# Seeding the layer norms' 1/sqrt from ScalarE's logarithm and exponential in a cross-attention and FFN kernel

**Profiler page.** The page is one execution under the profiler, slowest core; times in us unless marked ns, Lnnn a source line. Parts: engine busy times, 40 slices in busy tenths (PEclk is TensorE's granted clock), DMA queues, the critical chain, the costliest instruction groups (busy, mean ns, idle before and its releaser), DMA issues.

```text
span 574.4 us, 16084 instructions
## 1 busy us (share of the span) xinstructions
PE 505.4 (88%) x7018; PEld 440.8 (77%) x7018; DVE 438.4 (76%) x1077; ACT 230.6 (40%) x478; POOL 139.3 (24%) x115
## 2 busy tenths in 40 slices
PE   3978788899989998999989998999899999869857
PEld 3976677779877888778977887778887998658746
DVE  3767776878987898788877889779877886696753
ACT  1542345345532553346324562255424553442311
POOL 0057020433120704060302503070404322140010
PEclk9997989999999999999989999999989999987997
DMA  6910020011010200120010100020010001000000
GB/s 201 339 38 3 1 74 2 2 39 38 2 39 1 76 1 3 38 75 2 2 39 12 64 2 22 18 75 2 2 38 2 1 3 39 1 2 1 33 6 37
DMA packets 12637, 19.78 MB, mean 34 GB/s; under 512 B 3540, under 2 KB 3540, under 8 KB 12568
## 3 DMA queue, kind: packets, MB, share of 16 engines
q1 hardware_dynamic: 9384, 12.47, 6.5%
q10 hardware_dynamic: 3184, 6.29, 3.1%
HBM read 14.57 MB, written 4.19 MB: 33 GB/s over the span
## 4 chain that ended last, share of the span: by engine, by line
PE 64%; DVE 23%; ACT 7%; DMA 3%; issue 2%; SPq 0%; DVEq 0%
PE fill L976 37%; PE s_exp L1163 8%; PE o_ps L1104 4%; PE s_exp L1160 3%; PE o_ps L1111 3%; DVE top L905 3%; ACT prob L595 3%; DVE v_blk L729 3%; DVE half_vr L639 2%; DVE rden L851 2%; PE turn L1142 2%; DVE rstd L641 2%; DMA bcol<-in_L_xattn_bv_dram 2%; PE fill L1064 2%; DVE st L618 2%
## 5 line engine op out<-in xcount | busy, mean ns | idle before, releaser
L595 ACT ACTIVATE prob<-s_exp 128x1024 f32<-128x1024 f32 x64 | 65.8, 1029 | 193.5 <-PE s_exp L1163 193.5
L411 POOL TENSOR_TENSOR k_top<-qk,chan_mask 128x1024 fp32r<-128x1024 f32 x32 | 60.7, 1895 | 210.4 <-ACT qk L501 176.3
L905 DVE TENSOR_REDUCE top<-s_max 128x16 f32<-128x1024 f32 x64 | 77.9, 1216 | 18.0 <-PE s_max L1126 17.6
L1163 PE MATMUL s_exp<-qk_masked 64*128 64x128 f32 x1024 | 73.4, 284 | 0.0
L451 POOL TENSOR_TENSOR x_y<-x_y,bf_row 128x512 f32<-128x512 f32 x16 | 20.1, 1282 | 200.6 <-DVE x_y L805 200.6
L1163 PEld LDWEIGHTS s_exp<-qk_masked 64*128 64x128 f32 x1024 | 64.7, 194 | 0.0
L851 DVE RECIPROCAL rden<-o_ps 128x128 f32<-128x128 f32 x64 | 61.3, 958 | 3.7 <-PE o_ps L1111 1.7
L501 ACT ACTIVATE qk<-fill,bqk 128x256 f32<-128x256 f32 x64 | 28.5, 471 | 69.5 <-PE fill L976 69.5
L566 ACT ACTIVATE qk_masked<-qk,chan_mask 128x256 f32<-128x256 f32 x124 | 55.6, 500 | 0.0
L1104 PE MATMUL o_ps<-prob,ones 128*32 128x128 f32 x1024 | 41.7, 281 | 5.1 <-ACT prob L595 3.8
L1111 PE MATMUL o_ps<-prob,v_blk 128*32 128x64 f32 x2048 | 40.8, 220 | 0.0
(11 more groups left out here) (181 smaller groups left out, 1251.6 us busy)
## 6 DMA issues: line engine op xcount, KB each, us to landing
c_in<-in_ctx_dram SPq DMA_DIRECT2D x7, 512.0 KB, 3.6
x_in<-in_x_dram SPq DMA_DIRECT2D x7, 512.0 KB, 3.5
out_dram<-x_y SPq DMA_DIRECT2D x7, 512.0 KB, 2.8
qk<-in_L_xattn_Wk_dram ACTq DMA_DIRECT2D x1, 1024.0 KB, 5.5
qk_masked<-in_L_xattn_Wq_dram ACTq DMA_DIRECT2D x1, 1024.0 KB, 7.7
v_blk<-in_L_xattn_Wv_dram ACTq DMA_DIRECT2D x1, 1024.0 KB, 12.1
hT_xbo<-in_L_xattn_Wo_dram ACTq DMA_DIRECT2D x1, 1024.0 KB, 14.6
x_y<-in_L_ffn_W_dram ACTq DMA_DIRECT2D x1, 1024.0 KB, 19.0
```

Source lines behind the costliest of these rows:

```text
L411: nc.gpsimd.tensor_tensor(k_top[b % 2][:], k_sb[par][:, :, toks].unsqueeze(2).broadcast_to([P, KC, M, S]), chan_mask[:].unsqueeze(1).unsqu ...
L595: nc.scalar.activation(prob[:].rearrange("p a b c n -> p (a b c n)"), s_exp[:].rearrange("p a b c n -> p (a b c n)"), ACT.Exp, scale=SCALE)\
L905: nc.vector.tensor_reduce(top[:, :, 0:2 * M], s_max[:].rearrange("p r k m s -> p r (k m) s"), AX.X, ALU.max)\
L1163: last = mm(s_exp[:, r, kbl, mp, :], k_chan[b % 2][rows, kb, 2 * mp:2 * mp + 2].rearrange("p m s -> p (m s)"), q_par[b % 2][rows, kb].rear ...
```

**Timings so far.**

- Time, median of 3: 573.83 us (573.62 to 576.66)
- The profiled execution: 576.17 us, span 574.4 us
- TensorE busy: 505.4 us (88%)
- VectorE busy: 438.4 us (76%)
- ScalarE busy: 230.6 us (40%)
- GpSimd busy: 139.3 us (24%)
- Chain that ended last, by engine: PE 64%, DVE 23%, ACT 7%, DMA 3%, issue 2%
- Mean granted clock of TensorE: 0.967

**Task.**

```python
def _layernorm(x, eps=1e-05):
    m = jnp.mean(x, axis=-1, keepdims=True)
    v = jnp.var(x, axis=-1, keepdims=True)
    return (x - m) / jnp.sqrt(v + eps)

# x, ctx: (32, 64, 512); 16 heads, 4 channels m, dk = 8
def xattn(q, k, v, Wq, bq, Wk, bk, Wv, bv, interference, amp, Wo, bo):
    qh, kh, vh = proj(q, Wq, bq), proj(k, Wk, bk), proj(v, Wv, bv)
    qh, kh, vh = (t + 0.1 * amp[0] * jnp.einsum('bhsdi,hij->bhsdj', t, interference) for t in (qh, kh, vh))
    scores = jnp.einsum('bhqdm,bhkdm->bhqkm', qh, kh) / math.sqrt(dk)
    weights = jax.nn.softmax(scores, axis=3)
    out = jnp.einsum('bhqkm,bhkdm->bhqdm', weights, vh)
    return rows_of(out) @ Wo.T + bo

def ffn(h, W, b, A, B, gate_w, gate_b):
    # h W^T + b, plus a LoRA product whose rank (8, 16, 32 or 64) the gate's top score picks per token
    ...

x = x + xattn(_layernorm(x), ctx, ctx, ...)
x = x + ffn(_layernorm(x), ...)
```

**Patch.** Both norms' 1/sqrt(variance + eps) took twelve operations of VectorE: add eps, an integer shift, an integer subtraction for the first guess, and three Newton steps of three operations. ScalarE now computes ln(variance + eps) and exp(-0.5 of it), and VectorE makes one Newton step of four operations behind it. ScalarE's table with both functions is loaded by hand, as its first instruction and ahead of the weights' transfers that its queue issues. The seeds stand in ScalarE's order at the start of units 3 and 6 (and unit 1 of the first iteration), at the end of unit 6 in the last one, and ahead of the fills `k0` and `h1` in the pieces before and behind.

```diff
--- before.py
+++ after.py
@@ -34,9 +34,7 @@
 P = 128
 RANKS = (8, 16, 32, 64)
 LN_EPS = 1e-5
-RSQRT_GUESS = float(0x5F3759DF)
-NEWTON = 3
-NEWTON_STEPS = 3 * NEWTON + 2
+NEWTON_STEPS = 3
 
 
 def xattn_ffn(nc, x, ctx, wq, bq, wk, bk, wv, bv, inter, amp, wo, bo, wf, bf, la, lb, gw, gb, out):
@@ -226,7 +224,8 @@
         k_top = [sb(f"k_top{i}", [P, KC, M, S], F32R) for i in range(2)]
         st = sb("st", [P, 2, TT, 6])
         mv = sb("mv", [P, 2, TT, 2])
-        var = sb("var", [P, 2, TT])
+        eps = sb("eps", [P, 1])
+        log_var = sb("log_var", [P, 2, TT])
         rstd = sb("rstd", [P, 2, TT])
         half_vr2 = sb("half_vr2", [P, 2, TT])
         top = sb("top", [P, 2, P // 2])
@@ -292,6 +291,9 @@
         stats_done = [sem(f"stats_done{i}") for i in range(2)]
         stats_seen = sem("stats_seen")
         aggr_done = [sem(f"aggr_done{i}") for i in range(2)]
+        eps_made = sem("eps_made")
+        log_var_done = [sem(f"log_var_done{i}") for i in range(2)]
+        rstd_seeded = [sem(f"rstd_seeded{i}") for i in range(2)]
         newton_step = [sem(f"newton_step{i}") for i in range(2)]
         rstd_done = [sem(f"rstd_done{i}") for i in range(2)]
         normed = [sem(f"normed{i}") for i in range(2)]
@@ -396,6 +398,7 @@
             pool.wait_ge(ident_zeroed, 1)
             nc.gpsimd.affine_select(out=ident[:], in_=ident[:], compare_op=ALU.not_equal, fill=1.0, base=0,
                                     pattern=[[-1, P]], channel_multiplier=1).then_inc(ident_made, 1)
+            nc.gpsimd.memset(eps[:], LN_EPS).then_inc(eps_made, 1)
             nc.gpsimd.memset(top[:], 0.0).then_inc(tiles_zeroed, 1)
             nc.gpsimd.memset(pick[:], 0.0).then_inc(tiles_zeroed, 1)
             nc.gpsimd.memset(ones[:], 0.0).then_inc(tiles_zeroed, 1)
@@ -472,6 +475,7 @@
 
         @block.scalar
         def _(act):
+            nc.scalar.preload_act_table_set("natural_log_exp_and_others")
             for n, w in (("k", wk), ("q", wq), ("v", wv), ("o", wo), ("f", wf)):
                 if n == "q":
                     act.wait_ge(inter_loaded, 16 * (HB + 1))
@@ -479,6 +483,16 @@
                 elif n == "v":
                     act.dma_start(x_sb[:], x_t[0]).then_inc(x_loaded, 16)
                 act.dma_start(raw[n], w.rearrange("(c p) n -> p c n", p=P)).then_inc(w_loaded[n], 16)
+
+            def seed_rstd(which, n, tiles=range(TT), before=0):
+
+                js = slice(tiles[0], tiles[-1] + 1)
+                act.wait_ge(aggr_done[which], n * TT + (tiles[-1] + 1))
+                nc.scalar.activation(log_var[:, which, js], mv[:, which, js, 1], ACT.Ln, bias=eps[:, 0:1])\
+                    .then_inc(log_var_done[which], 1)
+                act.wait_ge(log_var_done[which], n + (before + 1))
+                nc.scalar.activation(rstd[:, which, js], log_var[:, which, js], ACT.Exp, scale=-0.5)\
+                    .then_inc(rstd_seeded[which], 1)
 
             def evac(it, name, body):
                 act.wait_ge(fill_done, it.done(name))
@@ -539,6 +553,8 @@
             for name in BEFORE.names:
                 if name == "k0":
                     weight_his(1, "q")
+                    act.wait_ge(eps_made, 1)
+                    seed_rstd(0, 0)
                     act.wait_ge(bank_drained[BEFORE.bank("bq")], BEFORE.drained("bq"))
                 elif name == "ag":
                     weight_his(2, "v")
@@ -586,9 +602,20 @@
                 if parts[-1] == M + 1:
                     last.then_inc(masked, 1)
 
+            def seeds(it, u):
+
+                g = it.g
+                if u == 3 and it.post:
+                    seed_rstd(1, g - 1)
+                elif it is ZERO and u == 1:
+                    seed_rstd(0, g + 1)
+                elif it.prep and u == 6 and g + 2 < NG:
+                    seed_rstd(0, g + 2)
+
             def iteration(it):
                 g = it.g
                 for u in range(UG):
+                    seeds(it, u)
                     for name in it.slots[0][u] + it.slots[1][u]:
                         do_fill(it, name)
                     act.wait_ge(shifted_done, g * UG + (u + 1))
@@ -600,10 +627,14 @@
                         pu = (u - 1) % UG
                         turn_out(g * UG + u, pu % 2, pu // 2)
                     masks(it, u)
+                    if it is FINAL and u == 6:
+                        seed_rstd(1, g, (0,))
 
             run_groups(iteration)
             turn_out(NG * UG, 1, BG - 1)
             for name in AFTER.names:
+                if name == "h1":
+                    seed_rstd(1, AFTER.g - 1, (1,), 1)
                 do_fill(AFTER, name)
 
 
@@ -625,24 +656,16 @@
                 dve.wait_ge(aggr_done[which], n * TT + (tiles[-1] + 1))
 
                 js = slice(tiles[0], tiles[-1] + 1)
-                v, r, t = var[:, which, js], rstd[:, which, js], half_vr2[:, which, js]
-                step, count = newton_step[which], n * NEWTON_STEPS + before * NEWTON_STEPS
-                nc.vector.tensor_scalar(v, mv[:, which, js, 1], LN_EPS, None, ALU.add).then_inc(step, 1)
+                v, r, t = mv[:, which, js, 1], rstd[:, which, js], half_vr2[:, which, js]
+                step, count = newton_step[which], (n + before) * NEWTON_STEPS
+                dve.wait_ge(rstd_seeded[which], n + (before + 1))
+                nc.vector.tensor_tensor(t, r, r, ALU.mult).then_inc(step, 1)
                 dve.wait_ge(step, count + 1)
-                nc.vector.tensor_scalar(t.bitcast(I32), v.bitcast(I32), 1, None, ALU.logical_shift_right).then_inc(step, 1)
+                nc.vector.scalar_tensor_tensor(t, v, LN_EPS, t, ALU.add, ALU.mult).then_inc(step, 1)
                 dve.wait_ge(step, count + 2)
-                nc.vector.tensor_scalar(r.bitcast(I32), t.bitcast(I32), -1.0, RSQRT_GUESS, ALU.mult, ALU.add).then_inc(step, 1)
+                nc.vector.tensor_scalar(t, t, -0.5, 1.5, ALU.mult, ALU.add).then_inc(step, 1)
                 dve.wait_ge(step, count + 3)
-                for k in range(NEWTON):
-                    nc.vector.tensor_tensor(t, r, r, ALU.mult).then_inc(step, 1)
-                    dve.wait_ge(step, count + (3 * k + 4))
-                    nc.vector.scalar_tensor_tensor(t, t, -0.5, v, ALU.mult, ALU.mult).then_inc(step, 1)
-                    dve.wait_ge(step, count + (3 * k + 5))
-                    last = nc.vector.scalar_tensor_tensor(r, t, 1.5, r, ALU.add, ALU.mult)
-                    if k < NEWTON - 1:
-                        last.then_inc(step, 1)
-                        dve.wait_ge(step, count + (3 * k + 6))
-                last.then_inc(rstd_done[which], 1)
+                nc.vector.tensor_tensor(r, r, t, ALU.mult).then_inc(rstd_done[which], 1)
 
             def ln_apply(which, n, src, dst, tiles=BOTH, before=0):
                 dve.wait_ge(rstd_done[which], n + (before + 1))
```

**Effect.** Change in run time: -3.1%.

The changed kernel takes 556.62 us (median; 555.9 to 557.54) against 573.89 us (573.62 to 576.66) before: ratio 0.9687, 95% interval 0.9658 to 0.9717, or 17.3 us less. The forecast was 562 us with a range of 558.5 to 567.5, so the kernel is faster as forecast, by more than forecast.

The account below looks back on a forecast made before the run. The prediction took TensorE, busy 88% of the span, to bound the kernel. Terms of -9.5 - 3 - 1.5 + 1 = -13 us, with 1 us given back for moved stalls, led to 562 us, between 558.5 and 567.5.

Parts of the forecast that it names:

- Unit 7's wait goes whole in five groups, 9.5 us: TensorE's wait for the transpose of the maxima behind unit 6: all of it goes, 1.9 us in each of five groups.
- The prediction named one operation that stood blocked: End of unit 6: one of VectorE's twelve small operations takes 1.75 us instead of 0.16 while GpSimd works on its tiles.
- 1 us given back for stalls that move: Stalls that move to other operations of VectorE: 1 us of the gain is given back.
- a ScalarE that is idle when the seed is due: Unit 6: the seed comes from a ScalarE that is idle then, leaving VectorE four operations, about 0.8 us.
- Two places in and behind the last group, 1.5 us each: Eight operations (1.6 us) and perhaps a stall go, the hop over ScalarE costs about 0.5 us: 1.5 us gained at each.
- The table load costs 1 us at the start: The 1.28 us load moves ahead of the first weight's transfer on ScalarE's queue, counted as 1 us lost.
- The rival, tables that change between logarithm and exponential: ScalarE: 34 loads of 1.28 us, 43.5 us, half on the path, ending near 583 us; slower given 0.03.
- The first groups, 1.5 us: The first groups give a gain of about 1.5 us.
- The second norm in the usual groups brought nothing, as forecast: Unit 3 of the usual groups: VectorE's time is not what ends the wait, so nothing comes of it.

**Why the forecast had the direction and most of the places right, and the size too small.**

The main cause is unit 6 of groups 1 to 5. VectorE computed 1/sqrt there with twelve small operations, and GpSimd started its product `k_top` while they ran (a unit is the attention of half the heads of one sequence; a group has eight, 0 to 7). Two of them then stood blocked until GpSimd's two operations ended (1.75 and 0.96 us instead of 0.16 us), the reduction behind them began 2.4 us later for it, and TensorE waited 1.93 us. Four operations end before GpSimd starts. It is not the number of operations as such: with all twelve kept, and only GpSimd held back until they were through, the kernel took 562.79 us instead of 573.94 us, which is 11.2 of the 17.3 us. Nor is it ScalarE: with one Newton step in place of three, all on VectorE (a coarser 1/sqrt), it took 556.13 us.

The Trainium skill states in "SBUF — State Buffer", section "Who interferes with whom", that a VectorE instruction with two SBUF inputs contends with a GpSimd instruction that reads SBUF, and that the later one blocks fully until the first ends. The trace agrees: `half_vr<-half_vr,var` ended at 225.10 us and `k_top` at 225.09 us. The reduction `top`, which reads PSUM, took 1.23 us beside `k_top` in the changed kernel, where its mean over all units is 1.22 us.

Point by point:

1. *Unit 7's wait goes whole in five groups, 9.5 us.* Right. The interval from unit 6's to unit 7's exponential on ScalarE (each unit has one) fell by 1.96 us in three of the groups, and the wait is gone in all five. The prediction named one operation that stood blocked; there were two, of 1.75 and 0.96 us. The stall passed to `oT_lo` (0.95 us instead of 0.28), which cost TensorE nothing.
2. *1 us given back for stalls that move, and a ScalarE that is idle when the seed is due.* The moved stalls cost nothing, but ScalarE was not idle, and about 1.0 us went there: unit 6 takes 0.2 us longer in each of five groups. ScalarE's two seeds stand ahead of its rounding of `xaT`, which comes 3.10 us behind unit 5's exponential instead of 2.67 us. With one Newton step on VectorE and no seeds, unit 6 was as short as before (7.9 us).
3. *Two places in and behind the last group, 1.5 us each.* The waits shrank by 1.4 and 1.0 us: from 3.78 to 2.39 us and from 5.64 to 4.66 us. The piece behind the last group became only 0.7 us shorter. The hop over ScalarE took 0.67 us of VectorE's time each, and the first operation behind it was still blocked for 0.7 us.
4. *TensorE's clock was left out of the sum, without a reason.* This is the step that failed. Behind the wait of 3.78 us in the last group TensorE ran at 0.63, 0.50 and 0.62 of its clock for 12 us, with 0.50 being 1.2 GHz; behind 2.39 us in the changed kernel it ran at 0.83 and 0.74 for 8 us. So the stretch from unit 3's to unit 4's exponential became 4.1 us shorter, of which about 2.5 us are the clock's. In groups 3 and 5 the 1.93 us were followed by a lower clock in that execution, another 1.5 us each. With unread matmuls in these waits, which ended no wait earlier, the kernel before took 569.18 us instead of 573.94 us: 4.8 us were in the clock, though the profiled execution of that kernel was 1.5 us faster also in a place without such matmuls.

   How long the half clock lasts does not follow from the length of the wait. With the twelve operations put back for the second norm alone, the last group's wait was 3.77 us as before, but the stretch took 13.20 us instead of 15.08 us; with one Newton step on VectorE a wait of 2.60 us was followed by 0.56, 0.50 and 0.54 of the clock for 11 us, and the stretch took 13.90 us. So the 2.5 us came with the change in the profiled execution, but no run shows that a wait shorter by 1.4 us brings them.

   That only some waits are followed by a fall fits the scatter of the kernel before by 4.7 us: its two fastest executions have a mean clock of 0.973, its three slowest 0.964 to 0.967; only one of its executions was traced. The Trainium skill says in "TensorE: Matmul & The Clock Gate", section "What's actually happening", that the gate follows how busy the array has been; the run with the filled waits agrees, with a clock of 1.00 where it was 0.50 to 0.63.
5. *The table load costs 1 us at the start.* Wrong: the load ran from 0.73 to 2.01 us, and the first weight's transfer was issued at 0.76 us, beside it, against 0.73 us before. The term was 0 or a gain: before, the load stood ahead of ScalarE's first own work, which began at 13.70 us there and at 12.86 us in the changed kernel. The first exponential started at 52.15 and 53.08 us in the two kernels that load the table first, and at 53.35 to 54.62 us in the four that don't; no run tests this move alone.
6. *The rival, tables that change between logarithm and exponential.* There is one table load of 1.28 us in the whole execution, as before. The two functions took 0.29 and 0.20 us. (562 us and half of 43.5 us would have been 584 us, not 583.)
7. *The first groups, 1.5 us.* The time up to group 0's unit 7 became 4.8 us shorter in the two profiled executions. Of this, 1.3 us are the wait in unit 7, and 1.6 us the earlier normed tile; ScalarE's seeds in units 1 and 6 took 0.4 us each back, so the change gave about 2.0 us here. Another 1.5 us are a clock of 0.66 in unit 4 before: this unit took 8.6 to 8.9 us in three of the six kernels measured and 7.3 us in the other three, with kernels with ScalarE's seeds on both sides. And 1.25 us lie ahead of the first exponential.

Added up by place in the two profiled executions, what can be put down to the change without the clock is 12.9 us: 9.8 us for the five waits, 2.1 us in and behind the last group and 2.0 us in group 0, less 1.0 us for the seeds' place on ScalarE. The forecast had 12 us. The other 7.4 of the 20.3 us are 6.2 us for the clock (3.1 us in groups 3 and 5, 2.5 us and 1.5 us in the last group and in group 0, less 0.9 us that the last group's unit 7 became longer) and the 1.25 us at the start. Against the medians, 17.3 us less 12.9 us leave 4.4 us for these two. That 12.9 us is near the forecast's 12 us is in part luck. The gains that the forecast named were 14 us in sum and came to 13.9 us, with 2.1 us instead of 3 in and behind the last group and 2.0 us instead of 1.5 in the first; the 2 us that it took off, for moved stalls and for the table, were nothing, and the 1.0 us of the seeds took their place.

The second norm in the usual groups brought nothing, as forecast: unit 3 takes the same time in all of them, before and after. With the second norm put back to twelve operations the time was 560.58 us, 4.0 us above the changed kernel; in the profiled executions 2.8 us of the difference lie in and behind the last group.

One point stays open: the last group's unit 7 took 8.3 us in the changed kernel and 7.4 us before, at a clock of 0.68 against 1.00. The wait for the maxima in it is 1.6 us before and 1.5 us after, so the change did not remove it. The fall was there as well with the second norm on its old operations (8.34 us) and in the kernel before with unread matmuls in other waits (8.47 us), so the seed's place in that unit doesn't bring it. With one Newton step on VectorE the wait was 0.45 us, the clock 1.00 and the unit took 6.22 us. What decides whether a wait of this length is followed by a fall was not settled.

**What to carry to other kernels.**

Before counting the operations that a change saves on VectorE, look for ones of the same form that take several times their usual time, and lay GpSimd's timeline beside them: if the long ones end when a GpSimd operation ends, moving or delaying that operation can be worth as much as removing the work (11.2 us here, for one wait in each of five groups). When a wait of TensorE shrinks, read the granted clock behind it and put what half clock costs there into the range rather than into the sum: in the last group 1.4 us less of waiting came with about 2.5 us from the clock in one kernel, and 1.2 us less of waiting with none in another.

**What the runs showed of the hardware.**

A table load that stands first in ScalarE's program did not hold back a transfer issued behind it on the same engine: load from 0.73 to 2.01 us, issue at 0.76 us (0.73 us without the load ahead of it).

The granted clock after equal waits is not the same each time: of five waits of 1.93 us in one execution, two were followed by some 5 us at 0.65 and 0.70, three by 5 us at 1.00. Nor does the half clock last in proportion to the wait: the stretch around the last group's wait took 15.08 us and 13.20 us with waits of 3.78 and 3.77 us, and 13.90 us and 10.97 us with waits of 2.60 and 2.39 us.
